# Graph network on one core: scaling of gathered rows on GpSimd, mask conversion on ScalarE, in the last convolution

## The diff under test

In the last convolution the scaling of `got` is issued by GpSimd, after the four gathers of the slot behind it, and the conversion of the mask by ScalarE. All other layers stay as they are.

```diff
@@ GpSimd @@
+            def scale_sources(n):
+                pool.wait_ge(got_loaded[n % 3], loads_of(n))
+                nc.gpsimd.tensor_tensor(got[:, n % 3, :, :], got[:, n % 3, :, :],
+                                        scale_row[:, :].unsqueeze(1).to_broadcast([P, QUAD, D]), ALU.mult).then_inc(
+                    got_scaled, 1)
+
...
                     for j in range(2):
                         collect_norm_x(j)
+                    pool.wait_ge(bn_row_out, s)
+                    for k in range(2):
+                        scale_sources(fused(s, k))
...
                     if k + 3 < FUSED:
                         collect(fused(s, k + 3))
+                    if s == LAST and k + 2 < FUSED:
+                        scale_sources(fused(s, k + 2))
                     if s == LAST and 0 < k < PLAIN:
                         collect_norm_x(k + 1)
@@ ScalarE @@
+            def find_same(n):
+                k = n % FUSED
+                act.wait_ge(f_summed, H * n)
+                nc.scalar.copy(same[:, :, :].rearrange("p c j -> p (c j)"),
+                               same_all[:, k * QUAD:(k + 1) * QUAD, :].rearrange("p c j -> p (c j)")).then_inc(same_made, 1)
+
...
                 high_p(m)
+                if s == LAST:
+                    find_same(n)
                 activate_p(m)
...
                         high_edges(n + 2)
+                    if s == LAST and k + 1 < FUSED:
+                        find_same(n + 1)
                     if k + 1 < FUSED:
                         messages(n + 1)
@@ VectorE @@
-                find_same(n)
+                if s < LAST:
+                    find_same(n)
...
-                if s > 0:
+                if 0 < s < LAST:
                     dve.wait_ge(bn_row_out, s)
                     scale_sources(n)
...
-                    if s > 0 and k + 1 < FUSED:
+                    if 0 < s < LAST and k + 1 < FUSED:
                         scale_sources(n + 1)
...
-                        find_same(n + 1)
+                        if s < LAST:
+                            find_same(n + 1)
```

## The computation

```python
def _gine_conv(x, e, src, dst, W, b):
    m = jax.nn.relu(x[src] + e)
    aggr = jax.ops.segment_sum(m, dst, num_segments=x.shape[0])
    return jax.nn.relu((x + aggr) @ W + b)

for i in range(L):                       # L = 4
    x = _gine_conv(x, e, src, dst, W_conv[i], b_conv[i])
    e = jax.nn.relu(e @ W_edge[i] + b_edge[i])
    x = _batch_norm(x, gamma[i], beta[i])
x = _gine_conv(x, e, src, dst, W_conv[L - 1], b_conv[L - 1])   # the last convolution
return x + init
...
x = _layernorm(x + _L0_gnn_ref(...), axis=-1)
x = _layernorm(x + _L1_gnn_ref(x, L1_gnn_W, L1_gnn_M, src, dst), axis=-1)
```

## The kernel as it stood

| | before |
|---|---|
| time, median of 3 runs | 4830.61 us (4828.52 to 4836.68) |
| the profiled execution | 4842.17 us, span 4840.4 us |
| busy over the span: PE, DVE, ACT, POOL | 89%, 78%, 67%, 51% |
| last convolution | about 3300 to 4050 us of the span |

### Its profile

How to read it: one execution, slowest core, us unless ns; L and a number is a source line. 1 busy time by engine, 2 the same in 40 slices (tenths; PEclk the granted TensorE clock), 3 DMA queues, 4 the chain that set the end, 5 groups by cost and what they waited for, 6 DMA issues and landing times.

```text
span 4840.4 us, 79056 instructions
## 1 busy us (share of the span) xinstructions
PE 4317.4 (89%) x26143; PEld 3656.5 (76%) x26143; DVE 3781.8 (78%) x8168; ACT 3249.0 (67%) x5538; POOL 2477.2 (51%) x2428
## 2 busy tenths in 40 slices
PE   5489999998999998999998999996888887998987
PEld 2148888877888887888887888885767776888886
DVE  8887766767888887888887888887999994555554
ACT  5477666766777776777776777775778774545444
POOL 0227777775666643233323323324666653777776
PEclk9799999999999999999999999998999998999999
DMA  0128888887888877888877888866888884555553
GB/s 24 45 75 299 306 298 303 307 293 250 305 303 305 304 262 258 306 303 303 304 256 262 304 305 304 303 249 231 296 305 295 301 285 132 178 174 170 168 173 122
DMA packets 383577, 1206.06 MB, mean 249 GB/s; under 512 B 70417, under 2 KB 96754, under 8 KB 382914
## 3 DMA queue, kind: packets, MB, share of 16 engines
q1 hardware_dynamic: 271266, 913.53, 52.8%
q0 software_dynamic: 111904, 287.45, 18.1%
HBM read 655.05 MB, written 545.67 MB: 248 GB/s over the span
## 4 chain that ended last, share of the span: by engine, by line
PE 48%; POOL 19%; DVE 15%; issue 11%; DMA 3%; ACT 2%; SPq 0%; DVEq 0%; ACTq 0%; POOLq 0%
PE ps_c L418 9%; PE ps_c L419 9%; PE ps_c L420 9%; POOL out_nodes L748 7%; POOL got L689 7%; PE ps_b L914 6%; PE ps_d L891 5%; PE ps_b L891 4%; PE ps_a L884 3%; POOL rows_f L689 3%; POOL rows_p L689 2%; DVE ln_stats L1950 1%; DVE zf_low L1901 1%; DMA ein<-in_edge 1%; DVE got L1639 1%
## 5 line engine op out<-in xcount | busy, mean ns | idle before, releaser
L689 POOL DMA_INDIRECT got<-nodes,src_row x1000 | 1024.5, 1025 | 1481.6 <-PE ps_b L914 936.5
L914 PE MATMUL ps_b<-same,got 128*128 128x128 f32 x4800 | 597.4, 278 | 47.8 <-issue 19.4
L914 PEld LDWEIGHTS ps_b<-same,got 128*128 128x128 f32 x4800 | 568.4, 194 | 55.3 <-issue 44.1
L1279 ACT ACTIVATE out_f<-ps_c,bias 128x512 f32<-128x512 f32 x500 | 338.5, 686 | 233.6 <-PE ps_c L420 233.4
L1235 ACT CAST zf_high<-z_f 128x512 fp32r<-128x512 f32 x500 | 296.4, 621 | 252.8 <-DVE z_f L1886 251.9
L418 PE MATMUL ps_c<-zp_high,wc_high 128*128 128x512 f32 x980 | 410.3, 419 | 26.6 <-DVE zp_low L1942 15.3
L418 PE MATMUL ps_c<-zf_high,wc_high 128*128 128x512 f32 x1000 | 425.3, 425 | 7.7 <-DVE zf_low L1901 7.7
L1258 ACT ACTIVATE got<-got 128x1024 f32<-128x1024 f32 x250 | 266.1, 1064 | 200.9 <-DVE got L1880 200.9
L419 PE MATMUL ps_c<-zf_low,wc_high 128*128 128x512 f32 x1000 | 400.6, 401 | 0.0
L420 PE MATMUL ps_c<-zf_high,wc_low 128*128 128x512 f32 x1000 | 399.0, 399 | 0.0
L419 PE MATMUL ps_c<-zp_low,wc_high 128*128 128x512 f32 x980 | 388.3, 396 | 0.0
(11 more groups left out here) (363 smaller groups left out, 11615.3 us busy)
## 6 DMA issues: line engine op xcount, KB each, us to landing
nodes<-res_f SPq DMA_DIRECT2D x250, 512.0 KB
rows_f<-nodes SPq DMA_DIRECT2D x250, 512.0 KB, 6.0
nodes<-res_p SPq DMA_DIRECT2D x245, 512.0 KB
edge_t<-e_out SPq DMA_DIRECT2D x200, 512.0 KB, 3.4
ein<-edge_t SPq DMA_DIRECT2D x200, 512.0 KB
plain_t<-out_p SPq DMA_DIRECT2D x196, 512.0 KB
rows_p<-plain_t SPq DMA_DIRECT2D x196, 512.0 KB, 6.6
ein<-in_edge SPq DMA_DIRECT2D x50, 512.0 KB
```

The costliest lines, as they stand in the source:

```text
L689: nc.gpsimd.indirect_dma_start(out=to, out_offset=None, in_=table, in_offset=bass.IndirectOffsetOnAxis(ap=index, axis=0)).then_inc(done, 16)
L914: last = nc.tensor.matmul(ps_b[:, h, c * P:(c + 1) * P], got[:, n % 3, c, h * P:(h + 1) * P], same[:, c, :], start=True, stop=True)
L1279: nc.scalar.activation(out_f[:, ho, :], ps_c[:, ho, :], ACT.Relu, bias=bias[:, ho:ho + 1]).then_inc(f_active, 1)
```

## Measured

The kernel needs nearly the same time, 0.33% more.

| | before | after |
|---|---|---|
| median of 8 runs | 4835.05 us (4828.52 to 4840.76) | 4847.78 us (4843.57 to 4854.92) |
| ratio | | 1.0033, 95% interval 1.0024 to 1.0042 |
| the profiled execution | 4842.17 us, span 4840.4 us | 4849.62 us, span 4847.5 us |

The kernel became slower: the medians differ by 12.7 us, 0.26%, and the ratio of the runs is 1.0033, so by 0.24 to 0.42%.

The account below looks back on a forecast made before the run. VectorE was taken to bound the last convolution, then GpSimd at 13.2 to 13.3 us a step against 14.0: 35 us saved in 50 steps, less 10 us for mutual delays, so 4830.6 - 25 is 4806 us, between 4772 and 4848.

Parts of the forecast that it names:

- I take off 10 us for VectorE and GpSimd delaying each other.: Last convolution: allowance of 10 us for mutual delays, taken off the 35 us saved in 50 steps.
- VectorE bounds the stage, and its work falls from 13.6 to 12.0 us a step; GpSimd becomes the limit at 13.2 to 13.3.: Last convolution: VectorE, 96.9% busy, sets the 14.0 us step; afterwards GpSimd does, saving 0.7 us a step.
- ScalarE waits 2.38 us a step for VectorE's sum, so the conversion delays nothing at first.: ScalarE, last convolution: the added mask conversion, estimated at 0.6 us, fits in that wait; ScalarE's work reaches 11.8 us a step.
- 1.19 and 0.42 us go off VectorE.: Last convolution, each step: the scaling, 1.19 us, and the mask conversion, 0.42 us, leave VectorE.
- The product itself: GpSimd, last convolution: 2.7 us for 1024 elements, double the 1.3 ns an element of a cast, for two inputs.
- The 0.3 us of issue: GpSimd, last convolution: 0.3 us of issue added to gathers and product, giving 13.2 to 13.3 us a step.
- the 0.6 forecast: GpSimd, last convolution: dropping VectorE's scaling gives about 0.6 us a step back on gathers, 10.9 to 10.3 us.
- The strongest rival named: Product and VectorE's operations hold each other up in SBUF; product 4.0 us, GpSimd 14.3 us a step, 4846 us; slower: 0.25.

## Review

### Why the prediction was wrong

The main cause of the measured 12.7 us: GpSimd's product cost more than the freed time on VectorE could bring. With the whole change but no product the kernel took 4812.6 us, 19.6 less than before (4832.2 in those runs); with the product it takes 4847.8, so the product costs 35 us (12.7 + 19.6, so 32, if each kernel is set against the kernel before in its own runs). In the profiles its price is 9.9 us at the start of the stage (third sum of messages 51.2 against 41.3 us after the batch normalisation's `shift` is known) and 30 us in the 45 steps from there to the 48th of the stage's 50 sums (14.27 against 13.60 us). The rest, 1.7 us more at the end of the stage and about 6 us less in the layers around it, where nothing differs, makes up the 35.

In the steps the price is VectorE held, not GpSimd's added work. The two `zp_low` instructions a step, which make the low part of a plain group and read two operands from SBUF, took 1434 ns each instead of 733 and ended 1.22 us after the product. GpSimd itself still waited 1.8 us a step for ScalarE's rows. And with the product two gathers earlier, 23 steps in a row took 13.59 us with every product in them and nothing held, as without any product (13.66). The TensorE clock is no rival: it was granted at 0.989 in the steps after and at 0.978 without the product.

- "I take off 10 us for VectorE and GpSimd delaying each other." This is the step that failed, by its size: the product cost 35 us in all, 30 of them in the steps. What was held is 1.4 us of `zp_low` a step, more than the scaling's 1.19 that VectorE had given away. It was measured on the instruction: with the product two gathers earlier `zp_low` was 734 ns again, but other instructions were held in many early steps, and the time stayed at 4849 us.
- The late start had no term at all. The product of the first step stood behind 20 gathers, and VectorE waited 25.7 us for it, where it had waited 6.9 us for the rows. With the first two products back on VectorE the start was nearly as before, yet the time stayed at 4847 us, as steps grew by 0.09 us. So the profile shows 9 us at the start, but no run shows that mending it alone pays.
- "VectorE bounds the stage, and its work falls from 13.6 to 12.0 us a step; GpSimd becomes the limit at 13.2 to 13.3." This failed too, and it overstated the gain: 0.7 us a step, 35 us, were counted before the 10 us were taken off, and 19.6 us were to be had. A share of 97% was taken for the only limit. A second ring stood 0.4 us below VectorE's: ScalarE's in-order work from the messages' ReLU to `z_f`, then VectorE's sum, low part and next sum, 13.5 us. Without any product nearly all steps took 13.5 us or more; with two of ScalarE's eight row operations a step left out as well, 1.0 us of its time, the mean was 12.88, and the time fell by another 37 us. So 1.61 us off VectorE could bring 0.55 us a step at most, and about 0.1 of that goes with TensorE's higher clock (0.978 instead of 0.942; among steps at 0.98 or more the means are 13.98 and 13.54 us). With the product in place this ring was not what set the step: VectorE was busy or held for 95% of it and did not wait for ScalarE. And GpSimd was nowhere the limit.
- "ScalarE waits 2.38 us a step for VectorE's sum, so the conversion delays nothing at first." True: with the conversion alone moved, the time was 4835.2 us against 4833.3, within the noise, and the step unchanged. But the same wait was read as slack of ScalarE alone; it is where the ring closes. From that ReLU to the end of `z_f`, ScalarE was busy 9.7 us without a gap in the trace before (3614.39 to 3624.05 us).
- "1.19 and 0.42 us go off VectorE." Only the first counted. The 0.42 us of conversion ran while TensorE turned `out_f` back into the bank just read, and VectorE's next operation needs that; with the conversion gone VectorE waits 0.43 us there. So VectorE's own floor was not 12.0 but 12.8 us, the step it reached with ScalarE's rows cut.
- The product itself was foreseen as 2.7 us and took 2.41. The Trainium skill's figure (GPSIMD Engine Reference, "Performance versus the Vector engine", 4497 ns for 2048 elements) gives an estimate of 2.25, and the trace is nearer to that. The 0.3 us of issue added to it did not arise: the product started 0.02 us after the gather ahead of it. Between 3500 and 3900 us the gathers got 0.18 us cheaper each in the mean of `mid` and `x_in` (1161 to 985 ns); those of `got` fell from 1005 to 971 ns only, so it is 0.8 us a step, near the 0.6 forecast.
- The strongest rival named was the right mechanism, a product and VectorE's operations holding each other up, and its price of 4846 us is within 2 us of the result. The number is luck. It was derived from a product of 4.0 us and a GpSimd at its limit; the product stayed at 2.41 us, and it was VectorE that was stretched. Its sum also leaves out the 0.3 us of issue that the forecast counts: 10.3, 4.0 and 0.3 are 14.6 us a step, not 14.3, which would have given about 4861 us.

The Trainium skill (SBUF — State Buffer, section "SBUF: two separate sides") says that a VectorE operation with two SBUF inputs and a GpSimd operation that reads SBUF exclude each other for a whole instruction, whichever starts first. The traces agree for `zp_low`, with both inputs in SBUF: its pair ended 1.22 us after the product in nearly all steps, while a sum with an operand in PSUM kept its 1.22 us beside a product of 2.38. On the order they differ: in the kernel with the product two gathers earlier, two VectorE instructions that had begun 0.6 and 0.7 us before the product's start on record were held to its end all the same.

What stays open: how much the steps' length depends on where the product falls (14.27 us behind the gathers, 14.35 with the first two products on VectorE, 14.14 two gathers earlier) was seen only in single profiles, and so was that a well placed product costs nothing. Open is also why the scaling alone on GpSimd, with the mask conversion left on VectorE, took 15 us more (4862.7 us) than both moves together.

### What to carry to other kernels

Before work is taken off an engine that is 97% busy, look for the second ring: follow an idle time of another engine ("waits 2.4 us for VectorE's sum") around until it closes, and add up the in-order work on it; the gain ends there. Before work goes to GpSimd, list the VectorE operations that read two operands from SBUF, tiny ones too, and the additions of a per-partition value, which were held here as well, and count each as held up to the product's end if it can meet it. And ask where the first instance stands in the new engine's queue.

### What the runs showed of the hardware

- Two VectorE instructions of 128x4, both inputs in SBUF, took 3.11 to 3.13 us instead of 0.24 beside GpSimd's product of 2.36 to 2.39 us: a tiny operation was held as long as a large one.
- A VectorE addition of a per-partition value to 128x512 float32, with one SBUF tensor as input, was held as well: a pair of 0.88 us took 3.73.
- GpSimd's issue of an indirect gather was itself delayed beside VectorE's scaling, 1.62 us instead of 0.95. Beside `zf_low`, which also reads two operands from SBUF, one took 1.42 us in the kernel without any product (at 3717.05 us). The mean over the gathers of `mid` was 1159 ns between 3500 and 3900 us before, 1160 with the mask conversion alone moved, 984 after, when the scaling had left VectorE, and 1059 without any product: where a gather falls counts too.
- In the stage before the change, steps in which the granted TensorE clock was 0.77 to 0.78 took 14.8 to 15.3 us, against 13.93 at full clock, with the same work in them; for a part of each the clock stood at its lower level (1.2 GHz).
